# First feed-forward of a two-layer gated cross-attention block: bias as six rows in the array, Gelu read from the PSUM banks, maximum taken from the squares, tiles staged further ahead

**Trace summary.** The page is one execution under the profiler, slowest core; times in us unless marked ns, Lnnn a source line. Parts: engine busy times, 40 slices in busy tenths (PEclk is TensorE's granted clock), DMA queues, the critical chain, the costliest instruction groups (busy, mean ns, idle before and its releaser), DMA issues. The chain is left out here.

```text
span 1124.3 us, 19812 instructions
## 1 busy us (share of the span) xinstructions
PE 992.5 (88%) x6202; PEld 578.6 (51%) x6202; DVE 693.1 (62%) x1187; ACT 540.8 (48%) x1224; POOL 513.3 (46%) x646
## 2 busy tenths in 40 slices
PE   0679999999999999899658569999999988998998
PEld 0335555555555555444223235777777764444543
DVE  2768778787878777396678534766666663323112
ACT  1345656565655656200376415777777773105400
POOL 2956766667666766100133205666666671110000
PEclk9999999999999999999888869999999999998999
DMA  7111121303122101341300002222222003204001
GB/s 219 43 57 58 51 66 42 89 28 89 31 86 65 42 19 30 140 160 65 112 1 29 20 19 67 66 66 65 65 65 65 0 1 143 73 1 159 0 29 38
DMA packets 24191, 69.23 MB, mean 62 GB/s; under 512 B 3162, under 2 KB 5338, under 8 KB 21719
## 3 DMA queue, kind: packets, MB, share of 16 engines
q1 hardware_dynamic: 18656, 58.01, 15.4%
q10 hardware_dynamic: 5492, 10.67, 3.6%
HBM read 64.99 MB, written 3.67 MB: 61 GB/s over the span
## 5 line engine op out<-in xcount | busy, mean ns | idle before, releaser
L1077 POOL TENSOR_SCALAR scratch<-scratch,rinv 112x375 f32<-112x375 f32 x256 | 155.4, 620 | 148.8 <-DVE rinv L944 148.8
L819 ACT ACTIVATE scratch<-ps,mxn 112x375 f32<-112x375 f32 x256 | 144.1, 571 | 59.0 <-DVE mxn L939 58.9
L1194 PE MATMUL ps<-arena 128*128 128x512 f16 x672 | 149.5, 385 | 2.3 <-PEq L600 2.3
L939 DVE TENSOR_REDUCE mxn<-ps 112x2 f32<-112x750 f32 x128 | 119.5, 933 | 41.7 <-PE ps L633 41.7
L1059 POOL TENSOR_TENSOR scratch<-scratch 128x896 f32<-128x896 f32 x64 | 104.5, 1633 | 60.1 <-DVE scratch L963 59.6
L684 PE MATMUL ps<-xnT,scratch 128*128 128x448 f16 x576 | 125.1, 364 | 3.8 <-DVE scratch L1014 2.4
L671 PE MATMUL ps<-scratch,kvn_hi 125*128 125x224 f16 x768 | 119.9, 260 | 4.4 <-DVE scratch L985 2.3
L656 PEld LDWEIGHTS ps<-ident,scratch 112*125 112x125 f32 x768 | 100.0, 188 | 42.4 <-issue 35.3
L1069 POOL TENSOR_TENSOR scratch<-scratch 128x375 f16<-128x375 f32 x128 | 115.3, 901 | 10.9
L656 PE MATMUL ps<-ident,scratch 112*125 112x112 f32 x768 | 106.5, 275 | 10.9 <-DVE scratch L1005 9.1
L829 ACT ACTIVATE scratch<-ps 125x672 f16<-125x672 f32 x128 | 94.2, 736 | 43.5 <-PE ps L656 42.5
(11 more groups left out here) (137 smaller groups left out, 1440.0 us busy)
## 6 DMA issues: line engine op xcount, KB each, us to landing
scratch<-in_wq SPq DMA_DIRECT2D x16, 512.0 KB, 5.0
scratch<-in_wo SPq DMA_DIRECT2D x16, 512.0 KB, 3.6
wabs<-in_w ACTq DMA_DIRECT2D x32, 256.0 KB, 3.0
scratch<-in_w SPq DMA_DIRECT2D x8, 1024.0 KB, 4.8
scratch<-in_W SPq DMA_DIRECT2D x8, 1024.0 KB, 6.4
scratch<-in_kcq SPq DMA_DIRECT2D x8, 512.0 KB, 5.5
scratch<-in_qr SPq DMA_DIRECT2D x32, 128.0 KB, 3.8
scratch<-in_kcq SPq DMA_DIRECT2D x8, 384.0 KB, 3.5
```

The costliest lines, as they stand in the source:

```text
L819: last = nc.scalar.activation(prob[0:S, s % 2, hh, :], scores_ps[0:S, hh, 0:L], ACT.Exp, bias=mxn[0:S, s % 2, hh:hh + 1], accum_out=rsum[0 ...
L939: nc.vector.tensor_reduce(mxn[0:S, s % 2, :], scores_ps[0:S, :, 0:L], AX_X, ALU.max, negate=True).then_inc(max_done, 1)
L1077: last = nc.gpsimd.tensor_scalar(prob[0:S, s % 2, hh, :], prob[0:S, s % 2, hh, :], rinv[0:S, s % 2, hh:hh + 1], P_SCALE, ALU.mult, ALU.mult)
L1194: last = nc.tensor.matmul(ps[:, b, :], a[:, h, ds(t * P, P)], c[:, h, :], start=(h == 0 and i == 0), stop=(h == H - 1 and i == 2))
```

**Starting point.**

| | us |
|---|---|
| median of three runs | 1122.6 (1120.31 to 1126.47) |
| the profiled execution, its own time | 1126.12 |
| its span, from the first to the last instruction | 1124.3 |

**Task.**

```python
def _layer_norm(x):                       # eps 1e-5
    mu = mean(x); xc = x - mu; var = mean(xc * xc)
    return xc * rsqrt(var + EPS_LN)
def _activation_quant(x):                 # one scale for each row
    scale = 127.0 / clip(max(abs(x), axis=-1), 1e-5)
    return clip(round(x * scale), -128, 127) / scale
def _weight_quant(w):                     # one scale for the whole matrix
    scale = clip(mean(abs(w)), 1e-8)
    return clip(round(w / scale), -1, 1) * scale
def _bitlinear(x, w, b):
    return einsum('bsd,fd->bsf', _activation_quant(_layer_norm(x)), _weight_quant(w)) + b
h = gelu(_bitlinear(x, w1, b1))
ffn = _bitlinear(h, w2, b2)               # then x = x + tanh(g_ffn) * ffn
```

**Modification.** The bias `b1` no longer goes through DVE. As the results in the bank are to be multiplied by the row's factor `fac`, the bank must hold `b1 / fac` beside the integer products. `1 / fac` is split into three bf16 parts and `b1` into three bf16 parts, and six pairs of parts form a stationary operand of 6 rows (`rowT`) and a moving one of 6 rows (`b1_rows`): one more matmul a bank. The parts of `b1` are made in `out_projection(0)` (POOL, and DMAs on ACT's queue by way of DRAM), those of `1 / fac` by DVE in `f0_scales`. Gelu then reads the four banks at once with `scale=fac`. The centring pass of ACT is gone: POOL's pass adds the negative mean and multiplies, and DVE's pass adds and subtracts the rounding constant. The maximum is that of the squares, and POOL takes both inverse roots in one instruction. The gated `b2` is added to `x` by POOL in `out_projection(0)`. The order of the steps on every queue changes. `[...]` shortens a long line here.

```diff
@@ f0_scales, and a new function that it calls
-            nc.vector.tensor_scalar(f, m_, nws[:, 0:1], None, ALU.mult)
+            link(nc.vector.tensor_scalar(f, m_, nws[:, 0:1], None, ALU.mult))
+            f0_scale_rows(dve, link, lo, hi)
+        def f0_scale_rows(dve, link, lo, hi):
+            r, parts = f0_row[:, lo:hi], f0_rows[:, lo:hi, :]
+            link(nc.vector.reciprocal(r, fac[:, lo:hi]))
+            link(nc.vector.tensor_copy(part(0), r))
+            link(nc.vector.tensor_tensor(r, r, part(0), ALU.subtract))
+            link(nc.vector.tensor_copy(part(1), r))
+            link(nc.vector.tensor_tensor(r, r, part(1), ALU.subtract))
+            link(nc.vector.tensor_copy(part(2), r))
+            nc.vector.tensor_copy(parts[:, :, 3:5], parts[:, :, 0:2])
+            nc.vector.tensor_copy(part(5), part(0)).then_inc(f0_rows_done, 1)
@@ out_projection(0), POOL
-                        f0_rstd(pool, 0, 0, NT - 1)
+                    pool.wait_ge(b_loaded, 32)
+                    for i in range(3):
+                        if i > 0:
+                            nc.gpsimd.tensor_tensor(b1_raw, b1_raw, b1_parts[:, i - 1, :], [...])
+                        nc.gpsimd.tensor_copy(b1_parts[:, i, :], b1_raw).then_inc(b1_chain, 1)
+                    nc.gpsimd.tensor_scalar(b2, b2, gates[:, 2:3], 1.0, ALU.mult, ALU.mult)
+                    def with_bias(t):
+                        pool.wait_ge(x_centred, t + 1)
+                        nc.gpsimd.tensor_tensor(x_sb[:, t, :], x_sb[:, t, :], b2,
+                                                ALU.add).then_inc(xb_done, 1)
+                    for t in range(NT - 1):
+                        with_bias(t)
+                    f0_rstd(pool, 0, 0, NT - 1)
+                    with_bias(NT - 1)
@@ out_projection(0), ACT
+                    act.preload_act_table(ACT.Gelu)
+                    act.dma_start(b1_raw, w["b1"] [...]).then_inc(b_loaded, 16)
+                    act.dma_start(b2, w["b2"].to_broadcast([P, D])).then_inc(b_loaded, 16)
+                    act.wait_ge(b1_chain, 5)
+                    act.dma_start(b1_d.rearrange("k p j -> p k j"), b1_parts) [...]
+                    for i, (lo, hi) in enumerate(((0, 3), (3, 5), (5, 6))):
+                        act.dma_start(b1_rows[lo:hi, :], b1_d[i:i + 1] [...])
@@ ffn0, SP and POOL
-                    sp.dma_start(b1, w["b1"].to_broadcast([P, F])).then_inc(s_b1, 16)
-                    sp.dma_start(b2, w["b2"].to_broadcast([P, D])).then_inc(s_b2, 16)
-                    nc.gpsimd.tensor_scalar(b2, b2, gates[:, 2:3], None, ALU.mult)
-                        nc.gpsimd.tensor_scalar(h_sb[:, t % 3, :], h_sb[:, t % 3, :],
-                                                sc[:, t, QSCALE:QSCALE + 1], MAGIC, ALU.mult,
-                                                ALU.add).then_inc(shifted, 1)
-                            nc.gpsimd.tensor_tensor(x_sb[:, k, :], x_sb[:, k, :], b2,
-                                                    ALU.add).then_inc(xb_done, 1)
+                    def power(t):
+                        pool.wait_ge(h_var, t + 1)
+                        nc.gpsimd.tensor_tensor(sc[:, t, RSTD:IMAX + 1], sc[:, t, VEPS:MAX2 + 1],
+                                                half_neg[:, 0:2], ALU.pow).then_inc(hrstd, 1)
+                    def scale(t):
+                        pool.wait_ge(hscale, t + 1)
+                        nc.gpsimd.tensor_scalar(h_sb[:, t % 3, :], h_sb[:, t % 3, :],
+                                                sc[:, t, NMEAN:NMEAN + 1],
+                                                sc[:, t, QSCALE:QSCALE + 1], ALU.add,
+                                                ALU.mult).then_inc(scaled, 1)
+                    for k in range(STEPS):
+                        if k < NT:
+                            power(k)
+                            scale(k)
+                        if 0 <= k - 3 < NT:
+                            norm_rstd(pool, m, k - 3)
@@ ffn0, DVE: front() and scale() go, scales() comes
+                    def scales(t):
+                        dve.wait_ge(squared, t + 1)
+                        nc.vector.tensor_scalar(s[:, VEPS:VEPS + 1], s[:, SQUARES:SQUARES + 1],
+                                                1.0 / F, EPS, ALU.mult, ALU.add)
+                        nc.vector.tensor_reduce(s[:, AMAX2:AMAX2 + 1], squares, AX_X,
+                                                ALU.max).then_inc(amaxed, 1)
+                        dve.wait_ge(amaxed, t + 1)
+                        nc.vector.tensor_scalar(s[:, MAX2:MAX2 + 1], [...]).then_inc(h_var, 1)
+                        dve.wait_ge(hrstd, t + 1)
+                        nc.vector.scalar_tensor_tensor(s[:, QSCALE:QSCALE + 1], [...])\
+                            .then_inc(hscale, 1)
+                        dve.wait_ge(hscale, t + 1)
+                        link(nc.vector.reciprocal(s[:, RECIP:RECIP + 1], s[:, QSCALE:QSCALE + 1]))
+                        nc.vector.tensor_scalar(s[:, FACTOR:FACTOR + 1], [...])
                     def rounded(t):
-                        nc.vector.tensor_scalar(hq[:, t % 2, :], h_sb[:, t % 3, :], MAGIC, 127.0,
-                                                ALU.subtract, ALU.min).then_inc(hq_done, 1)
+                        nc.vector.tensor_scalar(hq[:, t % 2, :], h_sb[:, t % 3, :], MAGIC, MAGIC,
+                                                ALU.add, ALU.subtract).then_inc(hq_done, 1)
+                    f0_scales(dve, link, 1, NT - 1, NT)
+                    for k in range(STEPS):      # quantise(4 + k) for k < 3, then, where they exist:
+                        mean(k); rounded(k - 1); norm_apply(k - 4); scales(k)
+                        finish(k - 3); norm_low(k - 5)
@@ ffn0, PE
                     def up(t):
                         pe.wait_ge(xqT_sb, t + 1)
+                        if t >= 1:
+                            pe.wait_ge(gelu_done, t)
                         for n in range(4):
-                                pe.wait_ge(h_done, 4 * t - 3 + n)
                             for c in range(DK):
                                 nc.tensor.matmul(ps[:, n, :], [...], stop=False)
+                            last = nc.tensor.matmul(ps[:, n, :], rowT[0:6, t, :],
+                                                    b1_rows[:, cols], start=False, stop=True)
+                        last.then_inc(up_done, 1)
+                    for k in range(STEPS):      # where they exist:
+                        up(k); turn_x(k + 2)    # turn_x: one more transpose, of the 6 row parts
+                        if k >= NT: down(k - 3)
+                        turn_h(k - 2)
+                        if k < NT: down(k - 3)
+                        norm_turn(k - 5)
@@ ffn0, ACT (xqT_out copies rowT, 6 x 128, ahead of xqT)
-                            nc.scalar.activation(h_sb[:, t % 3, :], h_sb[:, t % 3, :],
-                                                 ACT.Identity, bias=sc[:, t, NMEAN:NMEAN + 1])
+                        act.wait_ge(up_done, k + 1)
+                        if k >= 3:
+                            act.wait_ge(hq_done, k - 2)
+                        nc.scalar.activation(h_sb[:, k % 3, :],
+                                             ps[:, 0:4, :].rearrange("p a b -> p (a b)"),
+                                             ACT.Gelu, scale=fac[:, k:k + 1],
+                                             accum_out=sc[:, k, SUM:SUM + 1]).then_inc(gelu_done, 1)
+                        xqT_out(k + 2)
+                        act.wait_ge(h_mean, k + 1); act.wait_ge(amaxed, k)   # the latter for k >= 1
+                        nc.scalar.activation(squares, h_sb[:, k % 3, :], ACT.Square, [...])\
+                            .then_inc(squared, 1)
```

More of the change, by code:

```diff
@@ L1326, in ffn0 @@
             xq_late, a = view(arena, a, [NT - N_EARLY, D], BF16)
[L1327 removed]
+            xqT, a = view(arena, a, [NT, D], BF16)
+            rowT, a = view(arena, a, [NT, P], BF16)
             squares, a = view(arena, a, [F], F32)
@@ L1408, in link @@
                         dve.wait_ge(chain, n_chain[0])
[L1410 to L1416, removed]
-                                h_sb[:, t % 3, n * 512:(n + 1) * 512], ps[:, n, :],
-                                fac[:, t:t + 1], b1[:, n * 512:(n + 1) * 512], ALU.mult,
-                                ALU.add).then_inc(h_done, 1)
                     def mean(t):
@@ L1461, in finish @@
                         norm_stats(dve, m, t, x_sb)
-                    dve.wait_ge(s_b1, 16)
-                    for k in range(NT + 5):
-                        if k < NT:
-                            front(k)
-                        if k == 0:
-                            f0_scales(dve, link, 1, NT - 1, NT)
+                    f0_scales(dve, link, 1, NT - 1, NT)
+                    link(nc.vector.tensor_scalar(gated, nws[:, 1:2], gates[:, 2:3], 127.0,
+                                                 ALU.mult, ALU.mult))
```

(27 more changed lines are left out.)

145 lines of the change are left out of this document (75 added, 70 removed).

**Forecast.** DVE was taken to bound ffn0 at 12.1 us a tile. Its end, 553.55 + 83.0 + 3.0 = 639.55 instead of 662.44, gave -22.9 us: 1103.2 profiled, 1099.7 against the median, rounded to 1100; range 1093 to 1112.

**Outcome.** Faster: a run takes 1.4% less time than it did.

The changed kernel took 1107.37 us (median of four, 1106.17 to 1109.02) against 1122.92 for the one before (four runs, 1120.31 to 1126.47): a ratio of 0.986, 95% interval 0.9829 to 0.9892, or 15.6 us less. The forecast was 1100 with a range of 1093 to 1112: faster, as forecast, but by two thirds of the 22.9 us expected. The forecast's own range ended at 1106; the result lies above it, in the part that was added for the rivals A and D. The profiled execution took 1109.02 us, 17.1 less than the profiled one before; steps are read from these two.

The account below looks back on a forecast made before the run.

Parts of the forecast that it names:

- A: Rival in ffn0's DVE loop: `rounded` keeps 2.28 us, semaphore gaps add 0.3 a step; +9 us, 1109; chance 0.12.
- D: Rival: only the front pass is gained, as the two-tile lead costs a further `down` in the tail; 1111; chance 0.08.
- The pace that was named as a sign of being right: In ffn0's steps, variance to variance takes 8 to 9.5 us for tiles 3 to 6.
- The forecast start of `up(0)`: First tile of ffn0: `up(0)` starts about 2.0 us into a stage starting at 545.05.
- Before the stage: End of out_projection(0): DVE's small steps +1.65 us, POOL's bias passes +0.3 and +0.55; together 2.5 later, bounds 1.5 to 4.
- Durations: Prices for ffn0's steps: Gelu 2.0 us, POOL's pass 1.98, power 0.7, `rounded` 1.25, blocked quantising 1 to 1.5.
- B: Rival in ffn0: POOL's pass with two scalars of a row is slow, 6.3 us; +25 us, 1125; chance 0.07.
- the cold start: First tile of ffn0: `up(0)` takes 5.69 + 0.9, about 6.5 us, and ends at 553.55.
- a matmul of six rows: In each `up` of ffn0: costs like one of 128 rows, 0.226 us, so four more are 0.9 us a tile.
- my table: Forecast times of ffn0's steps after `up(0)`: variances of tiles 3 to 6 at 28.6, 37.1, 45.85 and 55.35 us.
- The tail: End of ffn0: tile 6's variance at 55.35, end at 83.0; PE idles 4 us with `turn_h(5)` ready.
- Rival C: PE's clock holds 1.2 GHz for all of ffn0, its loop 18.6 us instead of 9.3; +33 us, 1155; chance 0.05.

Follow-up runs that it names:

- e6: Changed kernel plus four more DVE passes of 128 x 512 in each of steps 0 to 5; 1119.91 us, 0.9954 of the kernel before.
- e10: Changed kernel with the edits of e1, e3 and e4 together, plus the four DVE passes of e6; 1110.65 us, 0.9885 of the kernel before.
- e7: Changed kernel with POOL's adding of b2 to x put back into ffn0, released by mean(k); 1103.46 us in one execution.
- e12: Changed kernel run again without an edit; 1109.01 us, 0.9877 of the kernel before.
- e4: Changed kernel plus 28 unread matmuls behind PE's last output projection tile, keeping PE running ahead of ffn0; 1104.68 us, 0.9835 of the kernel before.
- e1: Changed kernel with the bias matmul given all 128 rows, the added ones zero; 1103.19 us, 0.9821 of the kernel before.
- e3: Changed kernel with turn_h(k-2) ahead of down(k-3) on PE after the last up(); 1104.26 us, 0.9834 of the kernel before.
- e9: Changed kernel with the edits of e1, e3 and e4, plus rounding of tiles 4 to 6 ahead of the loop; 1089.02 us, 0.969 of the kernel before.

**Why the prediction was right, and where its size was off.**

- *The bound.* Right: DVE's list set 12.1 us, and e6 and e10 show that giving its load back brings steps of 10.4 to 11.3 us. The pace that was named as a sign of being right, 8 to 9.5 us for tiles 3 to 6, was missed: 9.97, 9.67 and 9.93.
- *Luck.* Only the range that was widened for A and D holds the result, and neither of these came. The mechanism was right; that the size is still inside is luck, since the four terms summed up below were together 5.8 us too small. The forecast start of `up(0)`, 547.05, was met (547.02) by two misses: it came 2.4 us into the stage and not 2.0, and the stage began 0.45 earlier.
- *Before the stage.* Forecast 2.5 us later, measured 2.55 (81.59 - 79.04). From tile 5's `add` to tile 6's it is 1.96 us more (1.65 + 0.3 forecast), from there to the stage 0.59 more (0.55); e7 takes 0.80 of it back. Both executions had a low clock in the first microseconds of the output projection (0.56 and 0.52); against e12 the difference is 0.9 only.
- *Durations.* Gelu 2.0 (1.97 measured), POOL's pass 1.98 (2.05), power 0.7 (0.70), `rounded` 1.25 (1.22), the blocked rounding of a tile, 1 to 1.5 us counted, 1.5 measured (2.01 for 0.48). `rounded` at 1.22 and POOL's pass at 2.05 refute rivals A and B.
- *The step that was mis-sized, first term: the cold start.* I gave `up(0)` 6.5 us from the 5.69 of the earlier trace rows. It took 9.0 and ended at 556.05, not 553.55: +2.5. The row of before held a start in which the clock rose some 4 us into `up(0)`; in the changed kernel it rose after some 8. I took one execution for a price. e4 shows what it costs: 4.3 us to the first maximum.
- *Second term: a matmul of six rows.* "Costs like one of 128" was read from the earlier trace rows, where groups of 64 rows stand among themselves. The matmul itself does; the two changes of row count do not: 0.43 us instead of 0.226, 0.8 a tile. The PE loop is 9.7 to 10.0 and not 9.3; in e1, with 128 rows, it is 8.85 to 9.1. Tiles 3 to 6 were 1.5 us later than in my table, in which a cold `down(0)` stood that did not come, since PE was late.
- *The first steps.* Parts of `up(1)` and `up(2)` ran cold as well, which I had warm: +1.5 to tile 3. Where six-row matmuls met a clock of 1.00, these steps took 8.64 and 8.64 (e7) and 6.83 (e4), 1.3 less than the 25.4 measured; the other 0.2 is not explained.
- *The tail.* 29.35 forecast, 29.65 measured, with 4.38 us of idling ahead of `down(4)` against 4.2. I saw this stretch and left it as a remark; e3 shows it was 3.8 us.
- *The sum.* 2.5 + 1.5 + 1.5 + 0.3 = 5.8 of the 5.9 us between the forecast end of 639.55 and the measured 645.42. The forecast of 1099.7 missed the median by 7.7 us. The other 1.8 are the step from the profiled execution to the median: I took off 3.5 us, as the profiled one before lay 3.5 above its median, but the changed one lay only 1.65 above its own. (The 16 us that the prediction says are won by tile 6's variance are 16.9 by its own figures; its sum uses these.)
- *Rival C* (the clock down for the stage) did not come: 1.00 in each step from tile 3 to tile 6. Its small brother did, in the first two steps. *D*'s further `down` is in the tail, and the tail still became 5.7 us shorter.

**What to carry to other kernels.**

When a change takes the bound from one engine, price the new bound's loop by starts in a row that has the same neighbours, not by the mean of a group whose neighbours are alike; a small matmul of another row count between full ones cost twice its columns. A cold start is a distribution: take its dearest case, and if an idle stretch stands before a stage, filling it can be worth as much as the change. Where two engines wait in turn, look for steps that can run in an earlier idle stretch (e9) or in front of a wait (e3).

**What the runs showed of the hardware that was not expected.**

- A change between matmuls of 128 and of 6 rows costs 0.11 us each way, since the next weights are not loaded ahead (1.28 against 1.08 us a bank).
- The same program's start differed by 1.86 us in the first maximum between two executions (clock 0.53 and 0.71 in the first 11.5 us), and `out_projection(0)` by 1.66 (0.52 and 1.00 in its first 3 us).
- Which of DVE and POOL pays for their exclusion is decided by 0.1 us: in e7 POOL began 0.07 us ahead and `rounded` took 2.28 us instead of 1.22; with `rounded(4)` DVE began 0.15 ahead, POOL paid 0.95 us and the DVE pass behind it 0.96.
